# Products of inner length 192 as five stacked float32r matmuls, with z and h turned around the down product

## The diff under test

h and z are cut exactly into a float32r high piece and a float32r low remainder (the value minus the high piece), and so are w1, w_route, w_gate and w_up. A product of inner length 192 is the sum high*high + low*high + high*low; its 576 rows are stacked into five matmuls with up to 128 rows each. The turns write 128 rows (two overlapping cuts of 128 columns), ScalarE makes three copies for each turned tile (rounding to float32r) and VectorE two subtractions. The weights are loaded in stacked pieces and split once, in the opening. f2, s2, y and the slot sums stay as they were. TensorE turns z of half n between s1 and s2, and h of half n+1 right after s2; before, both were turned at the start of the next half.

```diff
+    TERMS = ((0, 0), (1, 0), (2, 1), (3, 1), (4, 2))
...
-        w1 = sb("w1", [CHUNK, CHUNKS, FFN_CHUNKS * P])
+        w1 = sb("w1", [P, PARTS, FFN_CHUNKS * P])
...
-        h_t = sb("h_t", [CHUNK, CHUNKS, BANK])
+        h_t = sb("h_t", [P, 4, BANK])
...
+                def load_stacked(to, of, loaded, slow=False):
+                    for part, pieces in enumerate((((0, 0, 0, CHUNK), (CHUNK, 1, 0, P - CHUNK)),
+                                                   ((0, 0, 0, HALF), (HALF, 1, P - CHUNK, HALF)),
+                                                   ((0, 0, HALF, CHUNK - HALF), (CHUNK - HALF, 1, 0, CHUNK)))):
+                        for at, c, row, count in pieces:
+                            sp.dma_start(to[at:at + count, part:part + 1], of[row:row + count, c:c + 1], allow_slow_non_contiguous=slow).then_inc(loaded, 16)
...
                 def turn(of, c, made):
                     for t in range(QUAD):
-                        tr = nc.tensor.transpose(ps_turn[0:CHUNK, c, t * P:(t + 1) * P], of[:, t, c * CHUNK:(c + 1) * CHUNK], ident[:, :])
+                        tr = nc.tensor.transpose(ps_turn[:, c, t * P:(t + 1) * P], of[:, t, c * HALF:c * HALF + P], ident[:, :])
                     tr.then_inc(made.sem, 1)
...
-                        for c in range(CHUNKS):
-                            mm = nc.tensor.matmul(ps_big[:, k % 2, :], w1[:, c, k * P:(k + 1) * P], h_t[:, c, :], start=(c == 0), stop=(c == CHUNKS - 1))
+                        for part, side in TERMS:
+                            mm = nc.tensor.matmul(ps_big[:, k % 2, :], w1[:, part, k * P:(k + 1) * P].bitcast(F32R), h_t[:, side, :].bitcast(F32R),
+                                                  start=(part == 0), stop=(part == PARTS - 1))
                         mm.then_inc(f1_made.sem, 1)
...
-                            for c in range(CHUNKS):
-                                mm = nc.tensor.matmul(ps_big[0:SHARED_CHUNK, bank, :], weights[:, c, k * SHARED_CHUNK:(k + 1) * SHARED_CHUNK], z_t[:, c, :],
-                                                      start=(c == 0), stop=(c == CHUNKS - 1))
+                            for part, side in TERMS:
+                                mm = nc.tensor.matmul(ps_big[0:SHARED_CHUNK, bank, :], weights[:, part, k * SHARED_CHUNK:(k + 1) * SHARED_CHUNK].bitcast(F32R),
+                                                      z_t[:, side, :].bitcast(F32R), start=(part == 0), stop=(part == PARTS - 1))
                             mm.then_inc(made.sem, 1)
...
                     if not opening:
-                        z_turn(b, n - 1)
+                        if first:
+                            pe.wait_ge(high_split, 4)
+                            pe.wait_ge(low_split, 4)
                         route_stage(b, n - 1)
-                    h_turn(b, n)
                     f1_stage(b, n, first)
...
                     if not opening:
                         s1_stage(b, n - 1, False)
+                    z_turn(b, n)
+                    if not opening:
                         s2_stage(b, n - 1, False)
+                    if not final:
+                        h_turn(b, n + 1)
+                    if not opening:
                         slot_stage(b, n - 1, first, False)
...
+                def take_low(b, n, terms, turned, high, low, used, last_use):
+                    dve.wait_ge(used.sem, last_use)
+                    dve.wait_ge(turned.sem, turned.after(b, n * CHUNKS))
+                    dve.wait_ge(high.sem, high.after(b, n * 3))
+                    nc.vector.tensor_tensor(terms[0:HALF, 1, :].bitcast(F32R), ps_turn[0:HALF, 0, :], terms[0:HALF, 0, :], ALU.subtract).then_inc(low.sem, 1)
+                    dve.wait_ge(turned.sem, turned.after(b, n * CHUNKS + 1))
+                    dve.wait_ge(high.sem, high.after(b, n * 3 + 2))
+                    nc.vector.tensor_tensor(terms[:, 2, :].bitcast(F32R), ps_turn[:, 1, :], terms[:, 3, :], ALU.subtract).then_inc(low.sem, 1)
...
+                def low_of(parts, raw):
+                    nc.vector.tensor_tensor(parts[:, 1:4:2, :].bitcast(F32R), raw[:, 0:2, :], parts[:, 0:3:2, :], ALU.subtract).then_inc(low_split, 1)
...
+                def take_high(b, n, terms, turned, ready):
+                    act.wait_ge(turned.sem, turned.after(b, n * CHUNKS))
+                    nc.scalar.copy(terms[:, 0, :].bitcast(F32R), ps_turn[:, 0, :]).then_inc(ready.sem, 1)
+                    act.wait_ge(turned.sem, turned.after(b, n * CHUNKS + 1))
+                    nc.scalar.copy(terms[:, 3, :].bitcast(F32R), ps_turn[:, 1, :]).then_inc(ready.sem, 1)
+                    nc.scalar.copy(terms[HALF:P, 1, :].bitcast(F32R), ps_turn[HALF:P, 1, :]).then_inc(ready.sem, 1)
+
+                def high_of(parts, raw):
+                    nc.scalar.copy(parts[:, 0:5:2, :].bitcast(F32R), raw).then_inc(high_split, 1)
```

More of the change, by code:

```diff
@@ L6 @@
 BF16 = mybir.dt.bfloat16
+F32R = mybir.dt.float32r
 ALU = mybir.AluOpType
@@ L1330, in feed_forward_phase @@
     PAIRS = QUAD // 2
+    GROUPS = 3
+    PARTS = 5
+    HALF = P // 2
+    TERMS = ((0, 0), (1, 0), (2, 1), (3, 1), (4, 2))
     with ExitStack() as ctx:
@@ L1344, in feed_forward_phase @@
         wo = sb("wo", [CHUNK, CHUNKS, C])
-        w1 = sb("w1", [CHUNK, CHUNKS, FFN_CHUNKS * P])
+        w1 = sb("w1", [P, PARTS, FFN_CHUNKS * P])
         w2 = sb("w2", [P, FFN_CHUNKS, C])
-        gain = sb("gain", [CHUNK, CHUNKS])
-        w_route = sb("w_route", [CHUNK, CHUNKS, EXPERTS])
+        gain = sb("gain", [P, GROUPS])
+        w_route = sb("w_route", [P, PARTS, EXPERTS])
         route_bias = sb("route_bias", [P, EXPERTS])
-        w_gate = sb("w_gate", [CHUNK, CHUNKS, SHARED_CHUNKS * SHARED_CHUNK])
-        w_up = sb("w_up", [CHUNK, CHUNKS, SHARED_CHUNKS * SHARED_CHUNK])
+        w_gate = sb("w_gate", [P, PARTS, SHARED_CHUNKS * SHARED_CHUNK])
+        w_up = sb("w_up", [P, PARTS, SHARED_CHUNKS * SHARED_CHUNK])
         w_down = sb("w_down", [SHARED_CHUNK, SHARED_CHUNKS, C])
@@ L1370, in feed_forward_phase @@
         z = sb("z", [P, QUAD, C])
-        z_t = sb("z_t", [CHUNK, CHUNKS, BANK])
+        z_t = sb("z_t", [P, 4, BANK])
         silu = sb("silu", [SHARED_CHUNK, 2, BANK])
-        inter = sb("inter", [SHARED_CHUNK, SHARED_CHUNKS, BANK])
+        inter = sb("inter", [P, SHARED_CHUNKS, BANK])
         out = sb("out", [P, QUAD, C])
@@ L1397, in feed_forward_phase @@
         slot_sums = sb("slot_sums", [P, BANK])
+        w1_raw = hidden[:, :, :].rearrange("p k t -> p (k t)")[:, 0:GROUPS * FFN_CHUNKS * P].rearrange("p (g f) -> p g f", g=GROUPS)
+        route_raw = hidden[:, :, :].rearrange("p k t -> p (k t)")[:, GROUPS * FFN_CHUNKS * P:GROUPS * (FFN_CHUNKS * P + EXPERTS)].rearrange("p (g f) -> p g f", g=GROUPS)
+        shared_raw = inter[:, :, :].rearrange("p k t -> p (k t)")[:, 0:GROUPS * SHARED_CHUNKS * SHARED_CHUNK].rearrange("p (g f) -> p g f", g=GROUPS)
         ps_big = ps("ps_big", [P, 2, BANK])
@@ L1405, in feed_forward_phase @@
         totals = ps_route[:, 2 * QUAD * EXPERTS:(2 * QUAD + 1) * EXPERTS]
-        consts = 16 * 10
+        consts = 16 * 7
         w1_loaded = sem("w1_loaded")
@@ L1413, in feed_forward_phase @@
         w1_ready = sem("w1_ready")
+        W1_LOADS = 16 * 19
+        gate_loaded, up_loaded = sem("gate_loaded"), sem("up_loaded")
+        high_split, low_split = sem("high_split"), sem("low_split")
         heads_loaded = [sem(f"heads_loaded{n}") for n in range(2)]
@@ L1445, in feed_forward_phase @@
         h_ready = per_half("h_ready")
-        h_t_ready = per_half("h_t_ready", CHUNKS)
+        h_t_ready = per_half("h_t_ready", 3)
+        h_low = per_half("h_low", 2)
         hidden_ready = per_half("hidden_ready", FFN_CHUNKS)
-        z_t_ready = per_half("z_t_ready", CHUNKS)
+        z_t_ready = per_half("z_t_ready", 3)
+        z_low = per_half("z_low", 2)
         scored = per_half("scored")
@@ L1512, in _ @@
                 load(0, 0, True)
-                for to, of in ((gain[:, :], d["g2"]), (w1[:, :, :], d["w1"]), (ident[:, :], d["ident"])):
+                load_stacked(gain[:, :], d["g2"], w1_loaded, True)
+                load_stacked(w1_raw, d["w1"], w1_loaded)
+                load_stacked(route_raw, d["w_route"], w1_loaded)
+                for to, of in ((ident[:, :], d["ident"]),):
                     sp.dma_start(to, of).then_inc(w1_loaded, 16)
+                load_stacked(shared_raw, d["w_gate"], gate_loaded)
                 for to, of in ((w2[:, :, :], d["w2"]),
-                               (w_route[:, :, :], d["w_route"]), (route_bias[:, :], d["route_bias"]),
-                               (w_gate[:, :, :], d["w_gate"]), (w_up[:, :, :], d["w_up"]), (w_down[:, :, :], d["w_down"]),
+                               (route_bias[:, :], d["route_bias"]), (w_down[:, :, :], d["w_down"]),
                                (up_to[:, :], d["up_to"]), (ones[:, :], d["ones"]), (numbers[:, :, :], d["numbers"]), (place[:, :, :], d["place"])):
@@ L1521, in _ @@
```

(94 more changed lines are left out.)

## The computation

```python
def _L1_attn_ref(x, g1, g2, wq, wk, wv, wo, w1, w2):
    y = x + attention(rmsnorm(x, g1), wq, wk, wv, wo)
    h = rmsnorm(y, g2)
    ffn = jax.nn.gelu(h @ w1.T, approximate=False) @ w2.T      # 192 -> 768 -> 192
    return y + ffn

def moe_forward(hidden_states, Wg, e_bias, W_gate_up, W_down, Wsg, Wsu, Wsd):
    x = hidden_states.reshape(-1, H)                           # H = 192
    logits = x.astype(jnp.float32) @ Wg.T                      # 32 experts, best 6, at most 48 tokens each
    ...
    shared = jax.nn.silu(x @ Wsg) * (x @ Wsu) @ Wsd            # 192 -> 928 -> 192
    return (routed + shared).reshape(B, S, H)

t = t + _L1_attn_ref(_ln_t(t), ...)
t = t + _L1_ffn_ref(_ln_t(t), ...)
```

## The kernel as it stood

| | |
|---|---|
| time, median of 3 | 5130.78 us (5116.36 to 5134.85) |
| profiled execution: time, span | 5122.08 us, 5119.8 us |
| PE busy over the span | 4473.5 us (87%), 28016 matmul records |
| DVE, ACT, POOL busy | 3292.6, 2724.5, 2099.8 us |
| in 4500 to 4600 us: PE, DVE, ACT, POOL busy | 95.03, 24.38, 22.77, 5.71 us |
| granted clock in 4250 to 4300 us, in 4500 to 4600 us | 1.00, 0.93 |

### Profiler output for the unedited kernel

How to read it: one execution, slowest core, us unless ns; L and a number is a source line. 1 busy time by engine, 2 the same in 40 slices (tenths; PEclk the granted TensorE clock), 3 DMA queues, 4 the chain that set the end, 5 groups by cost and what they waited for, 6 DMA issues and landing times. The chain is left out here.

```text
span 5119.8 us, 94796 instructions
## 1 busy us (share of the span) xinstructions
PE 4473.5 (87%) x28016; PEld 2746.0 (54%) x28016; DVE 3292.6 (64%) x6576; ACT 2724.5 (53%) x4193; POOL 2099.8 (41%) x1240
## 2 busy tenths in 40 slices
PE   7746999999999999478798999999799999999798
PEld 3323555555555555355444454444455556655587
DVE  8758999999999999465688888888322232222100
ACT  2224888888888887254677777777322222221000
POOL 6538999999999999443100000000100000000121
PEclk9977999999999999698899999999799999999655
DMA  4542222222222211387311111111211011100342
GB/s 141 172 153 71 79 66 75 65 76 69 76 72 68 75 46 55 83 251 227 83 41 46 44 41 46 44 41 48 75 32 32 19 32 29 32 22 14 104 130 55
DMA packets 437127, 375.47 MB, mean 73 GB/s; under 512 B 228867, under 2 KB 340253, under 8 KB 437050
## 3 DMA queue, kind: packets, MB, share of 16 engines
q1 hardware_dynamic: 430362, 358.13, 24.9%
q0 software_dynamic: 6688, 16.41, 1.3%
HBM read 232.54 MB, written 142.34 MB: 73 GB/s over the span
## 5 line engine op out<-in xcount | busy, mean ns | idle before, releaser
L334 DVE CUSTOM_DVE_ANT_0 first_negated<-first_ps_scores,first_masks 128x1024 f32<-128x1024 f32 x768 | 923.3, 1221 | 178.5 <-PE first_ps_scores L247 115.4
L386 ACT ACTIVATE first_probs<-first_negated,first_row_min 128x1024 f32<-128x1024 f32 x768 | 866.0, 1156 | 220.9 <-DVE first_row_min L334 205.5
L259 PE MATMUL first_ps_probs_t<-first_ident,first_probs 128*128 128x128 f32 x6144 | 834.3, 277 | 110.1 <-DVE first_probs_t L343 58.9
L259 PEld LDWEIGHTS first_ps_probs_t<-first_ident,first_probs 128*128 128x128 f32 x6144 | 711.5, 142 | 331.7 <-ACT first_probs L386 119.6
L897 POOL TENSOR_TENSOR lepe_total<-lepe_total,lepe_product 96x1024 f32<-96x1024 f32 x360 | 865.8, 2405 | 2.1
L887 POOL TENSOR_TENSOR lepe_product<-lepe_image,lepe_weights 96x1024 f32<-96x1024 f32 x360 | 699.4, 1944 | 25.9
L334 DVE CUSTOM_DVE_ANT_0 second_negated<-second_ps_scores,second_masks 128x128 f32<-128x128 f32 (+7 forms) x768 | 568.0, 754 | 192.6 <-PE second_ps_scores L247 169.2
L386 ACT ACTIVATE second_probs<-second_negated,second_row_min 128x128 f32<-128x128 f32 (+7 forms) x768 | 590.4, 778 | 120.6 <-DVE second_row_min L334 106.8
L259 PE MATMUL second_ps_probs_t<-second_ident,second_probs 128*128 128x128 f32 x3456 | 523.4, 279 | 63.2 <-ACT second_probs L386 62.9
L247 PE MATMUL first_ps_scores<-first_keys,first_queries 96*128 96x512 bf16 x1536 | 465.7, 385 | 77.0 <-DMA first_keys<-split_k 59.7
L395 ACT COPY first_probs_t<-first_ps_probs_t 128x512 f32<-128x512 f32 x768 | 414.1, 591 | 175.3 <-PE first_ps_probs_t L259 171.9
(11 more groups left out here) (185 smaller groups left out, 6147.3 us busy)
## 6 DMA issues: line engine op xcount, KB each, us to landing
first_masks<-mask SPq DMA_DIRECT2D x96, 512.0 KB, 7.2
pf_w_in<-w_gate_up SPq DMA_DIRECT2D x32, 696.0 KB
split_k<-pa_parts SPq DMA_DIRECT2D x96, 192.0 KB
first_queries<-split_q SPq DMA_DIRECT2D x96, 192.0 KB, 2.7
first_keys<-split_k SPq DMA_DIRECT2D x96, 192.0 KB, 2.7
split_k<-pc_parts SPq DMA_DIRECT2D x96, 192.0 KB, 2.9
second_queries<-split_q SPq DMA_DIRECT2D x96, 192.0 KB
second_keys<-split_k SPq DMA_DIRECT2D x96, 192.0 KB
```

The source lines that it names most:

```text
L259: tr = nc.tensor.transpose(ps_probs_t[:, h % RING, (b - first) * P:(b - first + 1) * P], probs[:, i % 2, b * P:(b + 1) * P], ident[:, :])
L334: nc.vector.tensor_tensor_reduce(negated[:, i % 2, 0:wide], ps_scores[:, i % 2, 0:wide], added, -1.0, 3.0e38, ALU.add, ALU.min, row_min[:, ...
L386: nc.scalar.activation(probs[:, i % 2, 0:wide], negated[:, i % 2, 0:wide], ACT.Exp, bias=row_min[:, i % items:i % items + 1], scale=-1.0). ...
```

## Forecast, written ahead of the run

TensorE was taken to bound the feed-forward loop. A net 16.5 us a half, about 255 us over 16 halves, less some 15 us for the opening, gave a 240 us gain and 4890 us, range 4830 to 4970 us.

## Measured

Run time went down by 4.7%.

| | before | after |
|---|---|---|
| time, median of 3 | 5130.78 us (5116.36 to 5134.85) | 4887.50 us (4883.32 to 4891.35) |
| ratio to before, 95% interval | | 0.9532 (0.9500 to 0.9564) |
| profiled execution: time, span | 5122.08, 5119.8 us | 4891.35, 4889.6 us |
| feed-forward phase, first load to the next phase's first load | 1158.6 us | 915.2 us |
| TensorE records in the span | 28016 | 28432 |

What follows compares the result with a forecast made beforehand.

Steps and rivals of the forecast that it cites:

- The products: f1 and s1: float32r streams at bfloat16's one clock a column, one record per matmul; five take 1.07 us, not 1.72 us.
- The readers: s1: VectorE nearly keeps up, an `up` product may wait with weight load exposed; 1.15 us a product, 9.1 us less a half.
- The waits: Turning z and h around the down product hides waits of 0.93, 0.85 and 0.72 us, 2.5 us a half.
- The clock: f1 took 13.84 us instead of 10.3 us; fewer gaps before it regain 1.5 us of lost clock a half.
- Routing: Routing stage: 20 matmuls in place of 16 records cost 0.5 us more a half.
- The opening: Start of the phase: more loads and splitting the weights, at VectorE's 0.69 us per 512 columns, cost some 15 us.
- The sum: Whole kernel: net 16.5 us a half, about 255 us over 16 halves, with the opening's cost a 240 us gain.
- The rival: Float32r at two clocks a column: product 2.15 us, +150 us over the halves, about 5245 us; chance of slower 0.07.

## Afterwards

### Why the prediction was right

The forecast was 4890 us and the time 4887.5 us. The main cause of the gain is that TensorE, which bounds the feed-forward loop, does a product of inner length 192 in 1.16 us where it took 1.72 us. There are 352 of them; 352 x 0.56 us is 197 us of TensorE's time. The mechanism was the forecast's; the reason it gave for one size was wrong, and the opening was mis-sized.

Put on top of the moved turns, the float32r products took the kernel from 5040.4 to 4887.5 us, and the feed-forward phase from 1072.6 to 915.2 us, 157 us. Of the 40 us between 197 and 157, f1 took 17.6 us (16 us of them at half clock), routing 8.8 us and the y stage, in which the opening's later start lies, 8.7 us. The moved turns by themselves, with float32 products, brought 5122.6 down to 5040.4 us. Float32r by itself, with the turns at the start of the half, brought it to 5014.6 us, 108 us. In the phase alone the two parts save 86.0 and 119.6 us, 205.6 us, and together 243.4 us. The 38 us between are there because float32r makes the chain from turn to use longer: with the turns at the old place TensorE waited 2.24 us for z where it had waited 0.85 us, and its waits before routing, f1 and the shared expert's down product were 84.2 us over the phase where they had been 42.3 us.

Point by point:

- The products. The forecast was that a float32r matmul streams at the bfloat16 pace, one clock a column, so that five take 1.07 us. It is one record per matmul, but a record takes 0.231 us and not 0.213 us, 8% more, in s1 and nearly the same in f1. The bfloat16 pace itself was read rightly: in the kernel before, the slot sums' matmuls of 512 columns, which go in threes, each into its own strip of PSUM partitions, start 0.215 us apart from one three to the next. The Trainium skill, "TensorE: Matmul & The Clock Gate", section "Back-to-back issue gap", gives N/2.4 + 2.5 ns for an isolated matmul at full clock, 216 ns for 512 columns; the float32r records, each with its own 116 or 128 weight columns, are 15 ns above it, and the trace decides.
- The readers. The forecast raised s1's products to 1.15 us, by a wait on VectorE and a weight load exposed by it. The number was right (1.155 us) and its reason wrong, so this hit is luck: six records in a row start 0.23 us apart across the border of two products, with no wait. With the fifth matmul left out the product fell to 1.02 us, so the readers' floor lay 0.13 us below, and only there did the wait and the exposed weight load appear. The forecast had put the floor at 1.08 us, with 0.13 us from VectorE's end to TensorE's restart; that step took 0.06 us. The reader that did cost something was ScalarE, behind its table loads: 5.3 us of waits in s1 and 3.9 us in f1 over the phase. The two sizes, 9.1 us a half for s1 and 3.9 us for f1, came out as 8.7 us for s1 (462.4 less 14.1 us of waits less 308.6 us, over 16) and, by the pace of the products, 3.4 us for f1 (6 x 0.56 us).
- The waits. Three waits, before the shared expert's down product, before routing and before f1, were forecast to vanish, 2.5 us a half; 42.3 us over the phase became 2.9 us, which is 2.5 us a half. The third copy and the two subtractions ran beside the down product for z, and beside slot sums and routing for h, and TensorE did not wait for them.
- The clock. Forecast: 1.5 us a half of f1's loss comes back. f1 took 205.4 us before, 40 us more than 96 products at 1.72 us, and takes 136.5 us now, 26 us more than 96 products at 1.155 us: 0.9 us a half came back. Of the clock alone it was 1.3 us a half (38.9 less 18.8 us, over 16); new waits for Gelu took 0.2 us of it. With float32 products and moved turns f1 got back 2.0 us a half and ran at a granted clock of 1.00 in 15 of 16 halves; with float32r products, in the same order of work, only in 6 of 16. Float32r as such is not the reason: with a sixth matmul in each product it was 13 of 16. Why the half clock meets f1 in one kernel and not in the other stays open.
- Routing. 0.5 us a half forecast, 0.4 us measured (40.9 less 34.2 us over 16), or 0.55 us against the kernel with the turns alone moved.
- The opening. This term was mis-sized: 15 us forecast, for more loads and for splitting the weights on VectorE. The first f1 starts 32.4 us into the phase where it started 23.6 us into it, 8.8 us more. VectorE's subtractions ran beside other work. The 8.8 us are 4.5 us from the later and longer scaling of w1, 2.8 us in which ScalarE still rounds weights (w_gate's above all) before it scales h, and 1.6 us of longer chain from the turn to f1.
- The sum. That it came within 3 us is in part luck. The items above make 15.1 us a half, 241 us, where 16.5 us a half and "about 255 us" were forecast; the opening cost 6 us less than forecast; and 11 us of the phase came from places that the forecast put at nothing, 6 us of them from the turns, where less time passes at half clock.

The rival, float32r at two clocks a column, is refuted by the 0.231 us. The Trainium skill, "FP8 and Floating Point Precision", section "TensorE Precision Notes", has true float32 as four passes through the array. The trace before agrees: two records of 0.43 us for each matmul, four column times of 0.213 us at 2.4 GHz.

### What to carry to other kernels

Where TensorE is the limit, compare the time of the matmuls: with 512 columns a float32 one takes 0.86 us and a float32r one 0.231 us. For 192 rows that is 1.72 us for two against 1.16 us for five stacked ones. Six, which need no stacking, took 1.39 us, so they would still gain; stacking the terms to 128 rows is worth the last 0.231 us. With few columns it turns around, as routing shows. A split makes the chain from a transpose to its first use longer, so it pays fully only when other TensorE work, long enough for copies and subtractions, stands between the two. Before such a product is cut further, look at the engines that read its bank: here only 0.13 us is left in each second product until VectorE sets the pace, and ScalarE's table loads already cost 9 us of waits over the phase.

### What the runs showed of the hardware

- A float32r matmul of 512 columns takes 0.231 us back to back at a granted clock of 1.00, not the 0.213 us of 512 clocks; the 18 ns are the same with five and with six in a group. What they are was not isolated.
- With 32 columns and 128 weight columns, the float32r record is no shorter or longer than a float32 one: routing's 20 float32r records took 2.26 us up to the start of the next stage and its 16 float32 records 1.81 us, 0.113 us each in both. Five stacked matmuls are then slower than two float32 ones, which are four such records.
- A bfloat16 matmul of 512 columns with three weight columns starts 0.215 us after the one before it into the same strip of PSUM partitions, and three such matmuls into three strips start within 0.006 us of each other.
- Waits of 0.7 to 0.9 us among short matmuls went with about as much again lost in clock: moving the turns removed 41 us of waits and saved 86 us, with the granted clock in f1 at 1.00 in 15 of 16 halves instead of 3. The same waits did not cost clock each time (those 3 halves had them too), and the transposes moved with them.
- The half clock depends on more than the work just ahead of it: with the same slot sums and routing before f1, all of f1 ran at 1.00 in 6 of 16 halves with five matmuls a product, in 10 with four and in 13 with six.
